# One of three shifting copies issued by SyncE, x loaded sooner, the last row's hidden layer in halves

### Which function is being tuned?

```python
# x: [32, 128, 128]; each of the 32 rows has an expert e[b] of 8, and numbers zX[b], zY[b], zR[b]
W1[e] = wi + 2 * (common_wi_b @ common_wi_a + experts_wi_b[e] @ experts_wi_a[e])   # 512 x 128
W2[e] = wo + 2 * (common_wo_b @ common_wo_a + experts_wo_b[e] @ experts_wo_a[e])   # 128 x 512
y[b] = x[b] + relu(x[b] @ W1[e[b]].T) @ W2[e[b]].T
lap_x = left + right neighbour - 2 * y      # along the last axis, edges mirrored
lap_y = upper + lower neighbour - 2 * y     # along the middle axis, edges mirrored
out[b] = y[b] + zX[b] * lap_x + zY[b] * lap_y + zR[b] * y[b] * (1 - y[b])
```

### What does the change do?

SyncE issues one of the three shifting DMAs of units 6 and 7 (rows 22 to 25), in between its stores; GpSimd issues the other two. The loads of x are ordered anew: group 5 goes out together with group 4, and groups 6 and 7 one place sooner each, so that none is left behind the loop. For the last row, the hidden layer's second half goes to the other PSUM bank, and relu and the second product work by halves. TensorE reads the numbers of the experts for rows 8 to 31 in steps 4 to 9, four at a time, where it read them in every fourth step. VectorE forms the matrices of the last unit one unit later.

```diff
--- before.py
+++ after.py
@@ -48,6 +48,10 @@
 
 LAP_AT = {2: 2, 1: 1}
 LAP_FROM = 16
+
+X_AT = {2: (1,), 3: (2,), 4: (3,), 5: (4, 5), 6: (6,), 7: (7,)}
+
+SHIFTED_BY_TWO = (6, 7)
 SHIFTED = [u for u in range(NU) if UNITS[u].start < 26]
 
 Q_AHEAD = {4: {}, 2: {0: (0,)}, 1: {0: (0,)}}
@@ -140,9 +144,13 @@
         slot_dma = [sem(f"slot_dma{i}") for i in range(NS)]
         h_ready = sem("h_ready")
         relu_done = sem("relu_done")
+
+        h_left_ready = sem("h_left_ready")
+        relu_left_done = sem("relu_left_done")
         o_done = sem("o_done")
         y_done = sem("y_done")
         near_in = [sem(f"near_in{i}") for i in range(2)]
+        near_down = [sem(f"near_down{i}") for i in range(2)]
         far_done = sem("far_done")
         q_done = sem("q_done")
         side_done = sem("side_done")
@@ -225,6 +233,11 @@
                 rows = UNITS[u]
                 sp.wait_ge(res_done, u + 1)
                 sp.dma_start(out[:, rows], res[:, u % NR, 0:SIZE[u]]).then_inc(stored[u % NR], 16)
+
+            def shift_down(u):
+                sp.wait_ge(y_done, u + 1)
+                sp.wait_ge(far_done, u - 1)
+                sp.dma_start(near[1:P - 1, u % 2, 1, 0:SIZE[u]], y[2:P, u % YB, 0:SIZE[u]]).then_inc(near_down[u % 2], 16)
 
             load_xT(1)
 
@@ -240,12 +253,15 @@
             for b in range(NS, B):
                 if b % GROUP == 0:
                     load_xT(b // GROUP + 1)
-                    load_x(b // GROUP - 1)
+                    for g in X_AT[b // GROUP]:
+                        load_x(g)
                 if b % GROUP == 2 and b >= 18:
                     store((b - 18) // GROUP)
                 slot_by_dma(b, experts[b])
-            load_x(NG - 1)
-            for u in range((B - 20) // GROUP + 1, NU - 1):
+            shift_down(6)
+            store(4)
+            shift_down(7)
+            for u in range(5, NU - 1):
                 store(u)
             for k in range(NR):
                 sp.wait_ge(stored[k], 16 * len(range(k, NU, NR)))
@@ -289,7 +305,8 @@
                 nc.gpsimd.dma_start(both[0:P:P - 1], rows[1:P - 1:P - 3].unsqueeze(1).to_broadcast(
                     [2, 2, n * D])).then_inc(near_in[k], 16)
                 nc.gpsimd.dma_start(both[1:P - 1, 0], rows[0:P - 2]).then_inc(near_in[k], 16)
-                nc.gpsimd.dma_start(both[1:P - 1, 1], rows[2:P]).then_inc(near_in[k], 16)
+                if u not in SHIFTED_BY_TWO:
+                    nc.gpsimd.dma_start(both[1:P - 1, 1], rows[2:P]).then_inc(near_in[k], 16)
 
         @block.scalar
         def _(act):
@@ -343,12 +360,19 @@
                 for u in range(NU):
                     if t - BEGIN[u] in Q_AHEAD[SIZE[u]]:
                         factor_rows(u, Q_AHEAD[SIZE[u]][t - BEGIN[u]])
-                if t < B:
+                if t < B - 1:
                     act.wait_ge(h_ready, t + 1)
                     if t >= NH:
                         act.wait_ge(o_done, t - NH + 1)
                     nc.scalar.activation(hT[:, t % NH].rearrange("p c s -> p (c s)"), h_bank[t % 2][:, :],
                                          ACT.Relu).then_inc(relu_done, 1)
+                if t == B - 1:
+                    halves = hT[:, t % NH].rearrange("p (n c) s -> p n (c s)", n=2)
+                    act.wait_ge(h_left_ready, 1)
+                    act.wait_ge(o_done, t - NH + 1)
+                    nc.scalar.activation(halves[:, 0], h_bank[1][:, LEFT], ACT.Relu).then_inc(relu_left_done, 1)
+                    act.wait_ge(h_ready, B)
+                    nc.scalar.activation(halves[:, 1], h_bank[0][:, RIGHT], ACT.Relu).then_inc(relu_done, 1)
                 if t == LEAD:
                     act.wait_ge(coef, 4)
                 for u in range(NU):
@@ -447,7 +471,9 @@
                                         of[:, :, 1:D - 1:D - 3], ALU.add).then_inc(side_done, 1)
 
             def add_near(u):
-                dve.wait_ge(near_in[u % 2], 48 * (u // 2 + 1))
+                dve.wait_ge(near_in[u % 2], 16 * sum(2 if v in SHIFTED_BY_TWO else 3 for v in range(u % 2, u + 1, 2)))
+                if u in SHIFTED_BY_TWO:
+                    dve.wait_ge(near_down[u % 2], 16 * (SHIFTED_BY_TWO.index(u) // 2 + 1))
                 n = SIZE[u]
                 nc.vector.tensor_tensor(far[:, u % 2, 0:n], near[:, u % 2, 0, 0:n], near[:, u % 2, 1, 0:n],
                                         ALU.add).then_inc(far_done, 1)
@@ -508,7 +534,7 @@
                     finish(u - 1)
                 points(u)
                 local_terms(u)
-                if u == 1:
+                if u == 2:
                     mix_matrices()
             add_x(4)
             neighbours(4)
@@ -630,15 +656,26 @@
                 else:
                     pe.wait_ge(w2_scaled, 1)
                 for c in range(C):
+                    into = h_bank[b % 2]
                     if b == 0 and c == C // 2:
                         pe.wait_ge(slot_dve, slots_by(b, False))
-                    last = nc.tensor.matmul(h_bank[b % 2][:, c * S:(c + 1) * S], w1_slot[:, b % NS, c * P:(c + 1) * P],
+                    if b == B - 1 and c == C // 2:
+                        last.then_inc(h_left_ready, 1)
+                        pe.wait_ge(relu_done, b)
+                    if b == B - 1 and c >= C // 2:
+                        into = h_bank[0]
+                    last = nc.tensor.matmul(into[:, c * S:(c + 1) * S], w1_slot[:, b % NS, c * P:(c + 1) * P],
                                             xT[:, b], start=True, stop=True)
                 last.then_inc(h_ready, 1)
 
             def out_row(b, acc, e):
-                pe.wait_ge(relu_done, b + 1)
+                if b < B - 1:
+                    pe.wait_ge(relu_done, b + 1)
+                else:
+                    pe.wait_ge(relu_left_done, 1)
                 for c in range(C):
+                    if b == B - 1 and c == C // 2:
+                        pe.wait_ge(relu_done, B)
                     last = nc.tensor.matmul(acc, hT[:, b % NH, c],
                                             w2[:, bass.ds(e, 1), c * D:(c + 1) * D].rearrange("p a d -> p (a d)"),
                                             start=(c == 0), stop=(c == C - 1))
@@ -664,7 +701,6 @@
             experts = {}
             for t in range(B):
                 hidden_row(t)
-
                 if t in (0, 2):
                     experts.update(numbers(nc, itok_sb, mybir.EngineType.PE, 2 * t, 2 * t + 4))
                 if t == LEAD:
@@ -680,8 +716,9 @@
                         pe.wait_ge(y_done, u - NO + 1)
                     at = (b - UNITS[u].start) * D
                     out_row(b, o_bank[u % NO][:, at:at + D], experts[b])
-                if t % 4 == 0 and LEAD <= t < B - 4:
-                    experts.update(numbers(nc, itok_sb, mybir.EngineType.PE, t + 4, t + 8))
+
+                if LEAD <= t < LEAD + 6:
+                    experts.update(numbers(nc, itok_sb, mybir.EngineType.PE, 4 * t - 8, 4 * t - 4))
                 for u in units_at(t, LAP_AT):
                     laplace(u)
             for t in range(B, BEGIN[-1] + 1):
```

### Where does the old version spend its time?

How to read it: one execution, slowest core, us unless ns; L and a number is a source line. 1 busy time by engine, 2 the same in 40 slices (tenths; PEclk the granted TensorE clock), 3 DMA queues, 4 the chain that set the end, 5 groups by cost and what they waited for, 6 DMA issues and landing times. The chain is left out here.

```text
span 73.9 us, 1920 instructions
## 1 busy us (share of the span) xinstructions
PE 69.1 (93%) x630; PEld 66.1 (89%) x630; DVE 50.3 (68%) x146; ACT 36.3 (49%) x73; POOL 21.4 (29%) x43
## 2 busy tenths in 40 slices
PE   5999799999999999999999999999999999996950
PEld 5943699999999999999999999999989999995850
DVE  0039999900430888979783976497979994599980
ACT  0825386633094359336733863395755465455200
POOL 4009688600080044006200710080713562000000
PEclk9999999999999999999999999999999999999999
DMA  1999759799999999999999999999998676020512
GB/s 9 316 356 398 222 190 369 229 303 403 335 344 334 264 288 364 264 350 324 304 309 357 316 296 289 367 277 285 278 333 248 221 218 175 11 71 0 163 49 75
DMA packets 10889, 19.05 MB, mean 258 GB/s; under 512 B 1722, under 2 KB 3002, under 8 KB 10880
## 3 DMA queue, kind: packets, MB, share of 16 engines
q1 hardware_dynamic: 8928, 14.93, 59.5%
q0 software_dynamic: 1376, 3.41, 17.3%
q10 hardware_dynamic: 576, 0.59, 2.3%
HBM read 6.08 MB, written 2.10 MB: 111 GB/s over the span
## 5 line engine op out<-in xcount | busy, mean ns | idle before, releaser
L642 PE MATMUL bank<-w,hT 128*128 x256 | 33.4, 275 | 0.7 <-ACT hT L350 0.7
L635 PE MATMUL bank<-xT,w_slot 128*128 128x128 f32 x256 | 33.6, 276 | 0.0
L642 PEld LDWEIGHTS bank<-w,hT 128*128 128x128 f32 x256 | 30.9, 192 | 0.9 <-issue 0.9
L635 PEld LDWEIGHTS bank<-xT,w_slot 128*128 128x128 f32 x256 | 31.0, 192 | 0.5 <-issue 0.2
L350 ACT ACTIVATE hT<-bank 128x512 f32<-128x512 f32 x32 | 19.0, 594 | 20.6 <-PE bank L635 20.1
L289 POOL DMA_DIRECT2D near<-y x8 | 4.8, 594 | 33.4 <-DVE y L436 29.1
L337 ACT ACTIVATE q<-y,lin_far,neg_zr 128x128 f32<-128x128 f32 x26 | 11.6, 484 | 2.8 <-DVE y L436 2.8
L436 DVE TENSOR_TENSOR y<-bank,x_sb 128x512 f32<-128x512 f32 (+2 forms) x13 | 6.3, 482 | 8.6 <-PE bank L642 8.6
L467 DVE SCALAR_TENSOR_TENSOR local<-side,z_sb,point 128x128 f32<-128x128 f32 x31 | 9.1, 347 | 0.7
L458 DVE TENSOR_TENSOR point<-q,y 128x512 f32<-128x512 f32 (+2 forms) x12 | 5.9, 499 | 4.4 <-ACT q L337 4.3
L484 DVE SCALAR_TENSOR_TENSOR res<-far,z_sb,local 128x128 f32<-128x128 f32 x26 | 7.5, 347 | 0.2
(11 more groups left out here) (43 smaller groups left out, 32.8 us busy)
## 6 DMA issues: line engine op xcount, KB each, us to landing
w_slot<-w SPq DMA_DIRECT2D x28, 256.0 KB, 4.5
near<-y POOLq DMA_DIRECT2D x10, 252.0 KB, 5.1
xT<-in_xt SPq DMA_DIRECT2D x8, 256.0 KB, 4.3
x_sb<-in_xs SPq DMA_DIRECT2D x8, 256.0 KB, 4.5
out<-res SPq DMA_DIRECT2D x5, 256.0 KB, 4.6
near<-y POOLq DMA_DIRECT2D x6, 126.0 KB, 3.6
bw_sb<-in_bw SPq DMA_DIRECT2D x2, 256.0 KB, 3.3
a_sb<-in_a SPq DMA_DIRECT2D x2, 256.0 KB, 4.3
```

The source lines that it names most:

```text
L635: last = nc.tensor.matmul(h_bank[b % 2][:, c * S:(c + 1) * S], w1_slot[:, b % NS, c * P:(c + 1) * P], xT[:, b], start=True, stop=True)
L642: last = nc.tensor.matmul(acc, hT[:, b % NH, c], w2[:, bass.ds(e, 1), c * D:(c + 1) * D].rearrange("p a d -> p (a d)"), start=(c == 0), st ...
```

### How fast was the old version?

| quantity | value |
|---|---|
| time, median of 3 runs (lowest to highest) | 75.17 us (74.84 to 75.93) |
| the profiled execution's own time | 76.0 us |
| its span in the trace | 73.9 us |
| TensorE matmuls busy | 69.1 us (93%) |
| VectorE busy | 50.3 us (68%) |
| ScalarE busy | 36.3 us (49%) |
| GpSimd busy | 21.4 us (29%) |
| TensorE busy from 20 to 50 us | 30.0 of 30.0 us |
| TensorE busy from 60 to 66 us | 6.00 of 6.00 us |
| TensorE busy from 66 to 70 us | 3.28 of 4.00 us |
| TensorE busy from 70 to 73.9 us | 1.27 of 3.90 us |
| granted TensorE clock, whole span | 1.00 |
| DMA, mean | 258 GB/s |

### What was predicted before the run?

TensorE's work was taken to bound the kernel from 20 to about 68 us, so only the tail could gain: 0.72 us plus some 0.3 us, taken as 0.9 us. Forecast: 74.25 us, between 73.5 and 75.0 us.

### Faster or slower?

Run time went up by 0.51%.

| | before | changed |
|---|---|---|
| time, median of 20 runs (lowest to highest) | 75.31 us (74.81 to 75.98) | 75.72 us (75.03 to 77.21) |
| ratio to before, 95% interval | | 1.0051 (1.003 to 1.0073) |
| the profiled execution's own time, its span | 76.0 us, 73.9 us | 75.49 us, 73.4 us |
| TensorE / VectorE / ScalarE / GpSimd busy | 69.1 / 50.3 / 36.3 / 21.4 us | 68.9 / 50.3 / 36.6 / 20.6 us |
| TensorE busy from 66 to 70 us | 3.28 of 4.00 us | 3.97 of 4.00 us |

The kernel became about 0.4 us slower, where 1 us less had been forecast. Every ratio leaves out the runs that took over 1.5% longer than the fastest of their kernel.

A forecast was written before the change was run, and what follows sets the result against it.

The forecast's parts named there:

- VectorE's wait of 1.37 us: In the tail VectorE waits 1.37 us for copies of rows 22 and 23; the whole wait was expected to go.
- this doubt: The profiled execution, 76.0 us, was above the median, so its wait may be longer than usual; 0.9 us was taken.
- TensorE's idle time of 0.72 us: Before the last row's second product TensorE idles 0.72 us behind a late relu; all 0.72 us was to go.
- the last sum with x comes 1.0 us sooner: Row 31's sum with x, at 70.08 us before, was to gain 0.72 us and some 0.3 us more.
- The halves of relu and the numbers read sooner bring nothing: Last row's relu in halves and earlier reading of the numbers: no further gain, since TensorE then has no gap.
- the premise that TensorE is never idle up to 68 us: From 20 us to about 68 us only TensorE's own work counts, and the change leaves that work as it is.
- Behind the last sum with x all stays as it was: After row 31's sum with x, which takes 1.0 us, the prediction named no change and gave no size.
- The other side: GpSimd's two issues still land late, x loads delay copies of rows 16 to 19 by half a microsecond: 75.6 us.

### Why was the prediction wrong?

The main cause of the outcome: the change adds two waits to VectorE's program (for the copies that SyncE now issues), and these make the kernel's very last sum the 192nd instruction of VectorE in the trace, where it was the 190th. There VectorE stands still for 0.20 us with all that the sum needs present, and the 8 KB of VectorE's instructions that are loaded shortly behind this place now come ahead of the last store's data, so that one of the sixteen parts of that store lands 0.4 us behind the others. From row 31's sum with x to the end that makes 4.46 us instead of 3.86 us. Two idle one-column copies put ahead of VectorE's work in the kernel before brought the same hold and a late part (4.74 us) and made it 1.9% slower (ratio 1.0194, 1.0146 to 1.0241). Fifty such copies in the changed kernel took the hold and the late part away from the end (3.81 us). With one or six more ScalarE instructions in the kernel before, and with six in the changed kernel, the load stayed where it was. So the cause of the longer tail is shown. That the time as a whole falls when it is taken away is not: with the fifty copies the median of twelve runs is 75.79 us beside 75.49 us of the kernel before, and the ratio of 0.9933 (0.9893 to 0.9974) rests on the five shortest of them.

Step by step:

- *The copies of rows 22 and 23 land sooner, and VectorE's wait of 1.37 us goes.* It went. But it was sized from one execution, 76.0 us long where the median is 75.3 us. In two further profiles of the kernel before, with one and with six ScalarE copies added at its start, VectorE did not wait for these copies at all (in the one with a single copy it waited 2.07 us for those of rows 16 to 19 instead), and in a third, with two VectorE copies, 0.52 us; so a wait of this length is no lasting part of the kernel. The prediction named this doubt and took off 0.1 us for it, which was too little.
- *TensorE's idle time of 0.72 us ahead of the last product goes, and the last sum with x comes 1.0 us sooner.* In the trace it starts 1.14 us sooner, with rows that began 0.49 us later. From the start of row 0 to this sum it is 58.43 us in the changed kernel (10.51 to 68.94) and the same 58.4 us with six more ScalarE copies in it, but 59.38 us with fifty VectorE copies, where VectorE waits 1.31 us for the copies of rows 16 to 19. It is 60.06 us in the first profile of the kernel before, 59.99 and 59.05 us in those with one and with six ScalarE copies, 59.90 us in that with two VectorE copies. So in the least disturbed traces the gain ahead of the last sum is 0.6 us, and not 1.0 us; the rest comes and goes with waits for copies, in either kernel.
- *The halves of relu and the numbers read sooner bring nothing, as TensorE then has no gap that they would fill.* Wrong: where VectorE does not wait, in the kernel before with six more ScalarE copies, TensorE still loses 0.25 us behind the reading of the last numbers (54.84 to 55.99 us, where 0.90 us is usual) and 0.29 us before the last product, and the changed kernel loses neither. The first profile already had 0.18 us of the former (53.30 to 54.38 us), so the premise that TensorE is never idle up to 68 us did not hold either. With the halves alone taken back, the group of the last two rows' products grew from 1.95 to 2.20 us again; the reading of the numbers was not taken back alone, and its share goes by the place of the gap. These two are nearly all of the lasting gain.
- *Behind the last sum with x all stays as it was.* The prediction never said this; it carried the gain ahead of the sum to the end as if it were so, with no term for what two more instructions on the engine that ends the kernel could do. This is the step that failed: the tail grew by 0.6 us and took back the lasting gain.
- *The other side: late copies and x loads that delay earlier ones, with 75.6 us.* The time came out near it, for another reason: in the two first profiles VectorE's wait for the copies of rows 16 to 19 was 0.23 us, not longer than the 0.39 us before. In the others it goes from under 0.1 to 2.07 us with the kernel before and from 0.51 to 1.31 us with the changed one, which shows no growth.

What stays open: by these traces the lasting gain of 0.6 us (59.05 less 58.43) and the loss of 0.6 us come to nothing, and the measured loss is 0.4 us. The rows may begin later: without the six ScalarE copies they begin at 10.02, 10.23 and 10.63 us in the traces of the kernel before and at 10.51, 10.54 and 10.73 us in those of the changed one, which is too near to tell. VectorE's waits of 0.8 to 0.95 us for the copies of rows 8 to 11, which the changed kernel shows and the kernel before with two VectorE copies too, are not it: in the changed kernel TensorE is busy 10.0 of 10.0 us from 40 to 50 us, and with six more ScalarE copies, where that wait is missing, it takes the same 58.4 us up to the last sum.

### What carries over to other kernels?

Where a kernel ends on one engine's last instruction and one small store, look at how that engine's program got longer, not only at what its added instructions cost: a wait that takes no time can move an instruction load onto the end. The signs are an "issue" piece in the chain that ended last, a semaphore that is up before the instruction starts, and an instruction load that starts between the last store's issue and its first packet. Before a wait seen in one profiled execution is priced, compare that execution's time with the median, and look for the smaller gaps that stand behind the large one.

### What did the runs show of the hardware?

An engine's loading of its own program can be seen and can cost. VectorE's 192nd instruction in the trace was held for 0.20 us in four kernels, to the nanosecond alike (204 ns), and VectorE was idle 0.48 us ahead of it in a fifth. A load of 8 KB on queue q14 started 0.7 to 1.5 us after the start of that instruction, in all five; what ties the hold to the load, other than that both move with the instruction's number, no run shows. Where the load started 0.33 to 0.76 us after the last store's issue, in four kernels, one of the store's 16 parts came late and it landed in 1.9 to 2.3 us; in the four others none did, and it landed in 1.6 to 1.7 us. The Trainium skill, in "CRC Debugging" (Comparing the Two Runs), names queue 14 as that of the sequencers' instruction refills; the trace's row for q14 agrees, and the trace has instruction loads of 16 KB on q8 beside it. In "Runtime: NRT & Kernel Launch" (Instruction fetch mechanics) the Trainium skill says that the next block is fetched by the sequencer's own DMA queue, 16 KiB or 256 instructions at a time, and that crossing into it is mostly hidden. Here VectorE's loads are of 8 KB, and the 0.20 us were not hidden where the last sum was the one held; the measurement decides.
